# A gated cross-attention block with a quantised MLP on one core: keys projected ahead into the MLP's banks, the last group's MLP in the attention's banks, smaller steps, a new order

## The chip, the cores and the metric

One of the cores of a Trainium2 chip runs the whole kernel. The time is the device time of one execution in microseconds (us); lower is better. Profile times count from the start of the profiled span.

## The reference

32 batches, each of 128 query rows by 128 features, attend to a context of 120 rows, and an MLP of 128 to 512 to 128 features with inputs, weights and hidden values rounded to 8 bits follows. Both parts stand behind a layer norm and are added through a gate, the tanh of a scalar.

```python
x = x + tanh(g_xattn[0]) * xattn(layernorm(x), ctx, ctx, mask, W1, b1, W2, b2)
x = x + tanh(g_ffn[0])   * ffn(layernorm(x), w1, b1, w2, b2)
# xattn: qp = (q W1' + b1) W2' + b2, kp likewise from ctx;
#        softmax(qp kp' / sqrt(128) + mask) times ctx (the values are the context itself)
# ffn:   h = relu(quant(quant(x) quant(w1)' + quant(b1))); out = quant(h) quant(w2)' + quant(b2)
```

## The kernel before, in words

A tile is one batch: 128 rows by 128 features. The 32 tiles go in nine groups (`TILES`, two tiles in the first and the last, four in the others). The two projections are folded into one matrix `Mk` at the start, so that only the keys are projected. For each group the work passes through this line of steps (in brackets the engine and the line of the profile):

- `stats1` (VectorE, L600 to L605), `roots` (GpSimd, L349, the power -0.5 of the variance), `normalise_pool` or `normalise_dve` (GpSimd L357, VectorE L616, one instruction per tile);
- `transpose_x` (TensorE L429, into the PSUM bank `bank_T`) and `copy_xT` (ScalarE L553);
- `project_keys` (TensorE L416, two passes over 480 columns, into `bank_H[0]` for the first group and `bank_T` for all others) and `copy_keys` (ScalarE L548);
- `scores` (TensorE L439, into `bank_S`), `row_maxima` (VectorE L647, which adds the mask too), `exponentials` (ScalarE L559);
- `transpose_probs` (TensorE L448, into `bank_A`), `copy_probsT` (ScalarE L566), `attend` (TensorE L455, into `bank_A` again), `residual` (VectorE L659);
- `stats2`, `roots`, `quantise_pool` or `quantise_dve` (L365, L672), `transpose_xq` (TensorE L470, into the first half of `bank_H[0]`), `copy_xqT` (ScalarE L571);
- `hidden` (TensorE L481, four chunks, chunk c into `bank_H[c]`), `relu0` to `relu3` (ScalarE L580 or VectorE L682, one chunk each; the list `RELU_ON_ACT` says how many of a group's four go to ScalarE);
- `mlp_out` (TensorE: L491 writes a base into `bank_O`, L496 adds the four chunks in the order 0, 1, 2, 3), `result` (VectorE L690) and the group's output transfer (queue of SyncE, L323).

All eight PSUM banks are taken: T, S, A, O and four H. A step that writes a bank waits until the last content was read. `transpose_x(g)` waits until the keys of its group were copied out of `bank_T`, `project_keys(g)` waits until the transposed x of the group before was; `transpose_xq(g)` waits for relu 0 of the group before, as both use `bank_H[0]`, and `hidden` of each chunk for that chunk's relu of the group before.

Each engine runs its steps strictly in the order in which they were issued. That order is written out by hand: `schedule` sorts an engine's steps by the numbers in the table `DUE` (they are due times, used as sort keys alone). Four steps of a group, such as the four tiles of `scores`, are issued as one block. Loads (`LOADS`) are issued at the start, one on ScalarE's queue and 14 on SyncE's; the nine outputs follow on SyncE's queue in the order of groups.

At the start TensorE runs `OPENING` = 30 matmuls on zeros (`keep_warm`, L382); the list `FILLERS`, which can put more of them between steps, is empty. Buffers `xn`, `kpT` and the others between steps are rings of four groups.

Of the kernel before, what the change touches and what calls it, by code (L numbers as in the profile page):

```python
# [7 lines left out]
ALU = mybir.AluOpType  # L8
# [25 lines left out]
HBYTES_DVE = 2  # L34
LOADS = ['a', 'x0', 'm k0', 'x1', 'k1 v0', 'x2', 'k2 x3', 'w', 'v1 x4 k3', 'x5 v2', 'k4 x6 v3', 'k5 x7 v4',
 'k6 x8 v5', 'k7 v6', 'k8 v7 v8']
ACT_LOADS = [0]
OPENING = 30
FILLERS = []

DUE = dict(
    fold_mm1=[426],
    spread_gates=[503],
    transpose_x=[650, 1013, 1426, 1803, 2184, 2570, 3071, 3712, 4533],
    fold_mm2=[645],
    project_keys=[790, 821, 1244, 1559, 1941, 2358, 2806, 3386, 4283],
    scores=[912, 1158, 1715, 2025, 2410, 2962, 3597, 4080, 4640],
    transpose_probs=[1070, 1610, 2129, 2527, 3136, 3543, 4026, 4550, 4989],
    attend=[1296, 1846, 2270, 2718, 3298, 3750, 4195, 4698, 5088],
    fold_base=[1494],  # L50
    transpose_xq=[2112, 2675, 3109, 3684, 4167, 4613, 5006, 5373, 5655],
    hidden=[2222, 2857, 3438, 3956, 4314, 4786, 5253, 5535, 5813],
    mlp_out=[2614, 3174, 3838, 4406, 4862, 5142, 5395, 5666, 5918],
    copy_xT=[729, 1093, 1495, 1877, 2254, 2673, 3282, 4015, 4597],
    gate=[757],
    copy_ident=[789],
    copy_keys=[861, 942, 1356, 1696, 2114, 2491, 3001, 3532, 4355],
    negate_mask=[896],
    exponentials=[1018, 1544, 1963, 2304, 2792, 3381, 3864, 4389, 4895],
    copy_probsT=[1144, 1750, 2198, 2616, 3225, 3643, 4121, 4625, 5037],  # L60
    scale_weights=[1180],
    copy_base=[1926],
    copy_xqT=[2168, 2743, 3332, 3757, 4235, 4682, 5129, 5471, 5753],
    relu0=[2455, 2944, 3587, 4064, 4540, 4839, 5300, 5582, 5850],
    relu2=[2545, 3112, 3700, 4178, 0, 4971, 5414, 5696, 5921],
    relu1=[2581, 3055, 3807, 4284, 4731, 5072, 5357, 5639, 5885],
    relu3=[0, 3169, 0, 0, 0, 0, 0, 0, 0],
    stats1=[420, 617, 785, 1026, 1373, 1556, 1801, 2829, 3063],
    fold_cp1=[520],
    fold_cp2=[751],  # L70
    normalise_dve=[0, 915, 0, 0, 0, 0, 2504, 3286, 0],
    row_maxima=[986, 1275, 1931, 2272, 2739, 3337, 3793, 4252, 4773],
    reciprocals=[1157, 1770, 2353, 2820, 3147, 3588, 4047, 4765, 5129],
    residual=[1504, 2012, 2401, 2960, 3418, 3874, 4333, 4817, 5203],
    stats2=[1686, 2141, 2563, 3156, 3662, 4056, 4634, 4932, 5345],
    split_base=[2116],
    relu_dve3=[2362, 0, 3596, 4186, 4502, 5137, 5429, 5647, 5905],
    quantise_dve=[0, 2530, 0, 0, 0, 0, 0, 0, 5519],
    result=[2700, 3522, 3981, 4568, 5063, 5279, 5557, 5839, 6020],
    relu_dve2=[0, 0, 0, 0, 4437, 0, 0, 0, 0],  # L80
    roots=[521, 766, 1005, 1287, 1660, 1760, 1860, 2197, 2298, 2711, 3113, 3304, 3810, 4092, 4204, 4782, 5080, 5446],
    normalise_pool=[600, 875, 1114, 1487, 2025, 2398, 2811, 3404, 4304],
    widen_weights=[1387],
    quantise_pool=[1939, 2570, 2941, 3490, 3920, 4390, 4892, 5190, 5524],
    rstd1=[521, 766, 1005, 1387, 1487, 2304, 2825, 3327, 3887],
    rstd2=[1760, 2586, 2925, 3427, 3786, 4156, 4646, 5127, 5556],
    relu_dve0=[2395, 3042, 3646, 4067, 4557, 4860, 5142, 5580, 5848],
    relu_dve1=[2431, 3099, 3760, 4181, 4727, 4973, 5198, 5637, 5883],
)


class Share(list):


    def before(self, g):
        return sum(self[:g])
# [6 lines left out]
def flamingo_gated_block(nc, feed, rows, out, D, K, HID):  # L103
    P = feed.shape[0]
    B = sum(TILES)
    G = len(TILES)
    START = [sum(TILES[:g]) for g in range(G + 1)]
# [4 lines left out]

    XN_POOL, XQ_POOL = Share(XN_ON_POOL), Share(XQ_ON_POOL)
    XN_DVE, XQ_DVE = (Share(t - n for t, n in zip(TILES, part)) for part in (XN_ON_POOL, XQ_ON_POOL))
    RELU_ACT = [Share(int(c < n) for n in RELU_ON_ACT) for c in range(C)]
    RELU_DVE = [Share(int(c >= n) for n in RELU_ON_ACT) for c in range(C)]

    with ExitStack() as es:
# [117 lines left out]
        def wait_block(engine, name):  # L236
# [5 lines left out]
        gate_mm, fold_mm, fold_cp, quant8, quantd, w1_up, corr_mm, corr_cp, base_cp = (  # L242
            sem(n) for n in ("gate_mm", "fold_mm", "fold_cp", "quant8", "quantd", "w1_up", "corr_mm",
                                                            "corr_cp", "base_cp"))
# [5 lines left out]
            sem(n) for n in ("xT_out", "kp_out", "exp_done", "pT_out", "xqT_out"))  # L250
        h_act = [sem(f"h_act{c}") for c in range(C)]
# [6 lines left out]

        def wait_chunk(engine, c, g):

            if RELU_ACT[c][g]:
                engine.wait_ge(h_act[c], RELU_ACT[c].before(g + 1))
            else:
                engine.wait_ge(h_dve[c], RELU_DVE[c].before(g + 1))
# [4 lines left out]

        def wait_root(engine, norm, g):  # L270
            engine.wait_ge(rs_done, batch_of[norm, g] + 1)

        def wait_xn(engine, g):

            if XN_POOL[g]:
                engine.wait_ge(xn_pool, XN_POOL.before(g + 1))
            if XN_DVE[g]:
                engine.wait_ge(xn_dve, XN_DVE.before(g + 1))

        def wait_xq(engine, g):  # L280

            if XQ_POOL[g]:
                engine.wait_ge(xq_pool, XQ_POOL.before(g + 1))
            if XQ_DVE[g]:
                engine.wait_ge(xq_dve, XQ_DVE.before(g + 1))

        def tile(j):
            return slice(j * D, (j + 1) * D)

        def of(g, j=None, n=D):  # L290
            if j is None:
                return slice(START[g] * n, START[g + 1] * n)
            return slice((START[g] + j) * n, (START[g] + j + 1) * n)
# [33 lines left out]
        def _(pool):  # L327
# [14 lines left out]
            for i in range(HBYTES_DVE, RING):  # L342
                nc.gpsimd.memset(h16[i][:, :].bitcast(F32), BYTE_PAIR).then_inc(bytes_pool, 1)
# [399 lines left out]
```

## Time and profile before

| | |
|---|---|
| median of 3 runs | 65.33 us (65.17 to 65.5) |
| the profiled execution's own time | 65.13 us |
| its span, first to last instruction | 63.3 us |
| mean granted TensorE clock | 0.969 |
| busy share: TensorE matmul / weight load / VectorE / ScalarE / GpSimd | 89 / 71 / 78 / 77 / 73 % |

The profiled execution's time holds its span and 1.83 us around it; it lies 0.20 us below the median of the runs. A busy share is over the whole span. PE is TensorE's matmuls, PEld its weight loads, DVE VectorE, ACT ScalarE, POOL GpSimd, SP SyncE. A matmul that stands in a queue of others is listed with its whole passage, so that listed matmuls overlap and their mean length is longer than the step from one to the next.

### The profile page before, as it was taken

Reading aid. Unit: us, or ns where it says so; the run is one execution under the profiler, and the core shown is the slowest. Engines: PE = TensorE matmul, PEld = TensorE weight load, DVE = VectorE, ACT = ScalarE, POOL = GpSimd, SP = SyncE. Lnnn points to the kernel's source line nnn. Section 1 sums busy time; section 2 is a strip of 40 time slices with the busy share of each in tenths; the row PEclk is TensorE's granted clock in tenths of the full one; section 3 lists DMA queues with packets and bytes.
Section 4 is the critical chain, followed back from the end, with each engine's and each line's share of the span. In section 5 each row is a group of like instructions: output and inputs, shape, how many; then the busy total and the mean of one; then the engine's idle time right before and its main releaser. Section 6 shows DMA issues by size and latency. Waiting matters only on the chain.

```text
span 63.3 us, 1540 instructions
## 1 busy us (share of the span) xinstructions
PE 56.2 (89%) x476; PEld 44.7 (71%) x481; DVE 49.6 (78%) x210; ACT 49.1 (77%) x137; POOL 46.4 (73%) x96
## 2 busy tenths in 40 slices
PE   3995799897899999999999999999999979898720
PEld 3994447574488887994998599797878867547410
DVE  4798465569977997969996998999996996974730
ACT  0900626994987999999999999999997993969700
POOL 5969789989999989989969908979907979430000
PEclk9999955899999999999999999999999999999998
DMA  0899999999995000002000040040004004214042
GB/s 0 218 303 331 374 405 420 421 427 416 417 414 198 15 0 5 0 0 88 0 10 0 0 160 5 0 166 5 0 0 167 9 0 166 113 53 166 10 166 83
DMA packets 3466, 9.08 MB, mean 143 GB/s; under 512 B 385, under 2 KB 1026, under 8 KB 3458
## 3 DMA queue, kind: packets, MB, share of 16 engines
q1 hardware_dynamic: 3312, 8.85, 37.2%
q10 hardware_dynamic: 146, 0.13, 0.6%
q8 instruction: 4, 0.07, 0.4%
q14 instruction: 4, 0.03, 0.1%
HBM read 6.88 MB, written 2.10 MB: 142 GB/s over the span
## 4 chain that ended last, share of the span: by engine, by line
PE 51%; ACT 28%; DMA 9%; another core or an unknown queue 2%; SPq 2%; issue 2%; DVE 1%; ACTq 1%
ACT h L580 10%; PE bank_S L439 10%; PE bank_A L455 9%; DMA feed_sb<-in_feed 9%; PE bank_T L416 8%; ACT pr L559 7%; PE bank_O L496 7%; PE bank_H L481 5%; PE bank_T L429 5%; PE bank_A L448 4%; ACT xaT L553 2%; ACT prT L566 2%; PE bank_H L470 2%; SPq L312 2%
## 5 line engine op out<-in xcount | busy, mean ns | idle before, releaser
L349 POOL TENSOR_TENSOR rs<-ve,half 128x4 f32<-128x4 f32 (+1 forms) x18 | 16.9, 940 | 7.7 <-DVE nm L605 7.7
L580 ACT ACTIVATE h<-bank_H,fb_q 128x512 int8<-128x512 f32 (+1 forms) x27 | 16.5, 648 | 2.5 <-remote 1.5
L365 POOL TENSOR_SCALAR xq<-feed_sb,nm,rs 128x128 int8<-128x128 f32 x30 | 13.2, 454 | 0.6 <-POOL rs L349 0.2
L600 DVE BATCH_NORM_STATS2 st<-feed_sb 128x6 f32<-128x256 f32 x32 | 12.2, 418 | 1.4 <-DMA feed_sb<-in_feed 1.4
L559 ACT ACTIVATE pr<-sc,mn 128x120 f32<-128x120 f32 x32 | 12.3, 397 | 0.5 <-DVE mn L647 0.5
L357 POOL TENSOR_SCALAR xn<-feed_sb,nm,rs 128x128 f32<-128x128 f32 x28 | 12.2, 446 | 0.3
L659 DVE SCALAR_TENSOR_TENSOR feed_sb<-bank_A,rec,feed_sb 128x128 f32<-128x128 f32 x32 | 9.1, 342 | 2.3 <-PE bank_A L455 2.1
L439 PEld LDWEIGHTS bank_S<-kpT,xaT 128*128 128x128 f32 x64 | 8.7, 200 | 2.2 <-issue 1.7
L455 PE MATMUL bank_A<-feed_sb,prT 120*128 120x128 f32 x64 | 9.1, 281 | 0.3 <-ACT prT L566 0.3
L439 PE MATMUL bank_S<-kpT,xaT 128*128 128x120 f32 x64 | 9.2, 286 | 0.2 <-ACT xaT L553 0.2
L496 PE MATMUL bank_O<-w_q,h 128*128 128x128 bf16 x128 | 9.1, 219 | 0.2
L553 ACT ACTIVATE xaT<-bank_T 128x512 f32<-128x512 f32 (+1 forms) x9 | 5.0, 554 | 5.1 <-PE bank_T L429 5.1
L647 DVE CUSTOM_DVE_ANT_0 sc<-bank_S,mask_neg 128x120 f32<-128x120 f32 x32 | 7.2, 277 | 2.1 <-PE bank_S L439 2.1
L455 PEld LDWEIGHTS bank_A<-feed_sb,prT 120*128 120x128 f32 x64 | 7.9, 191 | 1.1 <-ACT prT L566 0.7
L690 DVE SCALAR_TENSOR_TENSOR y_sb<-bank_O,tg_out,feed_sb 128x512 f32<-128x512 f32 (+1 forms) x9 | 6.2, 689 | 3.0 <-PE bank_O L496 3.0
L416 PE MATMUL bank_T<-feed_sb,Mk 128*128 128x480 f32 (+1 forms) x16 | 8.2, 595 | 0.3 <-ACT xaT L553 0.2
L496 PEld LDWEIGHTS bank_O<-w_q,h 128*128 128x128 bf16 x128 | 7.5, 98 | 0.7 <-ACT h L580 0.7
L481 PE MATMUL bank_H<-xqT,w_q 128*128 128x512 bf16 (+1 forms) x31 | 7.3, 352 | 0.3
L559 ACT ACTIVATION_READ_ACCUMULATOR pr<-sc,mn 128x1 f32 x32 | 6.5, 202 | 0.0
L682 DVE TENSOR_SCALAR h<-bank_H,fb_q 128x512 int8<-128x512 f32 (+1 forms) x9 | 6.0, 682 | 0.1
L548 ACT ACTIVATE kpT<-bank_T,wk_neg 128x480 f32<-128x480 f32 (+1 forms) x8 | 5.0, 629 | 1.2 <-PE bank_T L416 1.1
L429 PE MATMUL bank_T<-ident,xn 128*128 128x128 f32 x32 | 5.6, 297 | 0.4 <-ACT kpT L548 0.4
(72 smaller groups left out, 80.4 us busy)
## 6 DMA issues: line engine op xcount, KB each, us to landing
feed_sb<-in_feed SPq DMA_DIRECT2D x3, 752.0 KB, 10.4
out_y<-y_sb SPq DMA_DIRECT2D x7, 256.0 KB, 2.0
feed_sb<-in_feed SPq DMA_DIRECT2D x2, 496.0 KB, 10.0
feed_sb<-in_feed SPq DMA_DIRECT2D x1, 624.0 KB, 12.8
feed_sb<-in_feed SPq DMA_DIRECT2D x1, 514.0 KB, 7.3
feed_sb<-in_feed SPq DMA_DIRECT2D x2, 256.0 KB, 4.7
feed_sb<-in_feed SPq DMA_DIRECT2D x1, 512.0 KB, 9.3
feed_sb<-in_feed SPq DMA_DIRECT2D x1, 504.0 KB, 14.0
```

Of the source, the lines that this page charges most:

```text
L349: nc.gpsimd.tensor_tensor(rs[:, cols], ve[:, cols], half[:, 0:cols.stop - cols.start], ALU.pow).then_inc(rs_done, 1)
L357: nc.gpsimd.tensor_scalar(xn[g % RING][:, tile(j)], x_of(g, j), nm1[:, of(g, j, 1)], rs[:, root_cols(1, g, j)], ALU.add, ALU.mult).then_in ...
L365: nc.gpsimd.tensor_scalar(low_byte(xq16[g % RING], tile(j)), x_of(g, j), nm2[:, of(g, j, 1)], rs[:, root_cols(2, g, j)], ALU.add, ALU.mult ...
L416: nc.tensor.matmul(bank_of_keys(g)[:, cols(g, K)], Mk[:, :], fed(f"k{g}"), start=True, stop=True).then_inc(kp_ready, 1)
L439: mm = nc.tensor.matmul(bank_S[:, j * K:(j + 1) * K], xaT[g % RING][:, tile(j)], kpT[g % RING][:, j * K:(j + 1) * K], start=True, stop=True)
L455: mm = nc.tensor.matmul(bank_A[:, tile(j)], prT[g % RING][:, tile(j)], v_of(g, j), start=True, stop=True)
L481: nc.tensor.matmul(bank_H[c][:, cols(g)], w1_q[:, c * P:(c + 1) * P], xqT[g % RING][:, cols(g)], start=True, stop=True).then_inc(h_ready, 1)
L496: mm = nc.tensor.matmul(bank_O[:, tile(j)], h16[g % RING][:, at].bitcast(BF16), w2_q[:, c * D:(c + 1) * D], start=False, stop=(j == TILES[ ...
L559: nc.scalar.activation(pr[i][:, j, :], sc[i][:, j, :], ACT.Exp, scale=-1.0, bias=mn[:, of(g, j, 1)], accum_out=den[:, of(g, j, 1)]).then_i ...
L580: nc.scalar.activation(low_byte(h16[g % RING], hcols(c, g)), bank_H[c][:, cols(g)], ACT.Relu, bias=fb1_q[:, c:c + 1]).then_inc(h_act[c], 1)
L600: nc.vector.bn_stats(st[:, at:at + 6], x_pair(g, j)).then_inc(st_done, 1)
L659: nc.vector.scalar_tensor_tensor(out=x_of(g, j), in0=bank_A[:, tile(j)], scalar=rec[:, of(g, j, 1)], in1=x_of(g, j), op0=ALU.mult, op1=ALU ...
```

## The change

What it does, part by part:

1. **Banks of the keys.** The keys of groups 0 to 3 are projected into `bank_H[0]`, `[3]`, `[1]`, `[2]`, which hold no hidden chunk yet. Only the keys of groups 4 to 8 go through `bank_T`.
2. **Fillers.** 25 instead of 30 matmuls on zeros at the start, then 26 behind the first fold matmul, 4 behind the first transposed probabilities, 2 ahead of `fold_base`. The gates' small matmul goes behind the second fold and into `bank_S`.
3. **The last group's MLP.** Its chunks 0 and 1 go to `bank_A` and `bank_S`, 2 and 3 to `bank_H[0]` and `[1]`, its output to `bank_T`.
4. **Step size.** Scores, maxima, exponentials, transposed probabilities, attend and residual go by pairs of tiles; normalise and quantise by single tiles; hidden and output by chunks, and the base of the output is a step of its own (`out_base`).
5. **Who does what.** VectorE normalises 11 tiles (4 before), quantises 3 (2) and does 10 relus (9); GpSimd and ScalarE do the rest. `xn` and `kpT` are no rings any more.
6. **Order.** A new `DUE` table, ranks instead of times, for all four engines.

The diff, cut to its core:

```diff
-RING = 4
-XN_ON_POOL = [2, 3, 4, 4, 4, 4, 3, 2, 2]
-XQ_ON_POOL = [2, 3, 4, 4, 4, 4, 4, 4, 1]
-RELU_ON_ACT = [3, 4, 3, 3, 2, 3, 3, 3, 3]
+XN = 'PPPPVPVVVVPPPVPVPVVPPPVPPPPPPVPP'
+XQ = 'PPPPPPPPVPPPPPPPPPPPVPPPPPVPPPPP'
+RELU = ['VAAA', 'AAAV', 'AVAV', 'AAVA', 'AAVA', 'AAAA', 'AAVA', 'AAVA', 'VVAA']
+KEYS_IN_H = 4
+MLP_BANKS = 4
+XQ_BANK = 'H0'
-OPENING = 30
-FILLERS = []
+OPENING = 25
+FILLERS = [26, 4, 2]
...
+    fold_mm1=[10],
+    keep_warm0=[15],
+    fold_mm2=[20],
+    spread_gates=[30],
+    transpose_x=[40, 80, 130, 180, 260, 390, 550, 770, 1030],
+    project_keys=[50, 60, 90, 150, 220, 310, 470, 640, 950],
+    scores=[70, 110, 120, 170, 210, 250, 270, 360, 400, 520, 580, 670, 700, 820, 850, 1090],
+    transpose_probs=[100, 190, 200, 290, 300, 410, 430, 560, 570, 680, 690, 860, 870, 1050, 1060, 1210],
+    keep_warm1=[105],
+    attend=[140, 230, 240, 340, 350, 480, 490, 620, 630, 760, 800, 960, 970, 1120, 1130, 1260],
+    keep_warm2=[155],
+    fold_base=[160],
+    transpose_xq=[280, 450, 600, 780, 910, 1100, 1230, 1340, 1430],
+    hidden0=[320, 510, 660, 840, 1020, 1160, 1280, 1380, 1470],
+    hidden1=[330, 540, 750, 890, 1040, 1170, 1290, 1440, 1480],
+    out_base=[370, 650, 830, 980, 1150, 1270, 1370, 1490, 1560],
...
+    mlp_out1=[530, 720, 880, 1080, 1220, 1300, 1390, 1520, 1590],
+    negate_mask=[10],
+    gate=[20],
+    copy_xT=[30, 80, 120, 150, 210, 300, 390, 490, 620],
+    copy_keys=[40, 60, 110, 170, 180, 250, 350, 450, 570],
...
+    copy_xqT=[230, 320, 400, 500, 580, 650, 710, 760, 790],
+    relu2=[280, 440, 510, 0, 0, 720, 0, 0, 830],
+    relu1=[290, 420, 0, 590, 640, 690, 750, 800, 0],
+    relu3=[330, 0, 0, 600, 670, 730, 770, 810, 820],
+    relu0=[0, 370, 470, 530, 610, 680, 740, 780, 0],
...
         def bank_of_keys(g):
-
-            return bank_H[0] if g == 0 else bank_T
...
+        KEY_BANKS = [bank_H[0], bank_Q if MLP_BANKS < C else bank_H[3], bank_H[1], bank_H[2]]
...
+            return KEY_BANKS[g % C] if g < KEYS_IN_H else bank_T
...
+        def turn(c, g):
+
+            return C * g + c if g < LAST else C * g + c - 2
+
+        def hidden_ps(c, g):
+            bank = (bank_A, bank_S)[c] if g == LAST and c < 2 else bank_H[turn(c, g) % MLP_BANKS]
+            return bank[:, 0:TILES[g] * D]
+
+        def out_ps(g):
+            return (bank_O if g < LAST else bank_T)[:, 0:TILES[g] * D]
...
             def transpose_x(g):
...
-                    elif j == 0:
-                        pe.wait_ge(kp_out, g + 1)
...
+                    if t == START[g]:
+                        wait_bank_T()
+                        in_T.append((xT_out, g + 1))
...
+            def scores(p):
+                g = GROUP[p]
+                if HALF[p] == 0:
+                    pe.wait_ge(xT_out, g + 1)
+                    pe.wait_ge(kp_out, g + 1)
+                if g and HALF[p] == 0:
                     pe.wait_ge(masked, START[g])
...
+                elif p == 0:
+                    pe.wait_ge(gated, 1)
+                for t in (2 * p, 2 * p + 1):
...
+            def row_maxima(p):
+                dve.wait_ge(s_ready, FIRST[GROUP[p] + 1])
```

## Rows read from the trace of the kernel before

**Rows 1.** The page of the profile: busy time, and TensorE's granted clock in 40 slices

```profile
PE 56.2 (89%) x476; PEld 44.7 (71%) x481; DVE 49.6 (78%) x210; ACT 49.1 (77%) x137; POOL 46.4 (73%) x96
...
PEclk9999955899999999999999999999999999999998
```

**Rows 2.** Busy time in three stages: stretch, its length, engines' busy us (instructions), clock

```profile
7.84:17.70 9.86, 9.07 (x40) 5.67 (x40) 6.98 (x36) 7.41 (x23) 9.16 (x19) 0.83 1.02 418
17.70:44.10 26.40, 26.23 (x229) 22.62 (x233) 23.59 (x118) 25.61 (x75) 22.86 (x43) 1.00 0.16 60
44.10:60.30 16.20, 14.62 (x163) 11.21 (x165) 13.14 (x38) 13.59 (x34) 8.37 (x16) 1.00 0.18 67
```

**Rows 3.** The chain of work that ended last, one group's turn: start us, us, what

```profile
34.63 0.81 PE bank_T L416 x2
...
35.49 0.81 PE bank_H L481 x3
...
37.85 0.44 PE bank_T L429 x4
...
39.41 0.89 PE bank_O L496 x16
```

**Rows 4.** The same chain, pieces of the first stage

```profile
2.09 5.61 DMA feed_sb<-in_feed
...
7.84 1.62 PE bank_T L416 x2
9.46 0.86 PE bank_S L439 x4
...
14.89 0.64 PE bank_T L429 x4
...
16.15 1.51 ACT pr L559 x8
...
18.03 0.90 PE bank_S L439 x8
```

**Rows 5.** Half microseconds of the start, columns as in Rows 2

```profile
5.50:6.00 0.50, 0.14 (x1) 0.14 (x2) 0.50 (x2) 0.00 (x0) 0.45 (x2) 1.00 1.10 371
...
8.00:8.50 0.50, 0.50 (x2) 0.15 (x2) 0.13 (x1) 0.37 (x2) 0.50 (x2) 0.67 1.06 412
...
11.00:11.50 0.50, 0.50 (x3) 0.17 (x1) 0.50 (x2) 0.50 (x5) 0.50 (x3) 0.50 1.02 416
```

**Rows 6.** Timeline of TensorE (start, length, instruction, count): first keys, keys at full clock, fourth group's scores

```profile
7.01 0.67 PE L416 MATMUL bank_H<-feed_sb,Mk 128*128 128x240 f32 x2 [0.19 <-DVE wk_neg L634]
...
13.07 0.98 PE L416 MATMUL bank_T<-feed_sb,Mk 128*128 128x480 f32 x2
...
20.96 1.04 PE L439 MATMUL bank_S<-kpT,xaT 128*128 128x120 f32 x8
```

**Rows 7.** The opening's matmuls (length ns min/median/max, first and last start); weight loads of the folds

```profile
L382 PE MATMUL bank_H<-zeros_h x30: 289/314/314, 1.0 to 4.0; 128*128 128x128 bf16 x30
...
4.05 0.55 PEld L389 LDWEIGHTS bank_H<-feed_sb 128*128 128x128 f32 x2
...
5.86 0.30 PEld L393 LDWEIGHTS bank_H<-Wc 128*128 128x128 f32 x2 [0.75 <-DVE Wc L627]
```

**Rows 8.** Timeline of ScalarE, four instructions that it stood still for (in brackets)

```profile
15.55 0.60 ACT L553 ACTIVATE xaT<-bank_T 128x512 f32<-128x512 f32 x1 [0.81 <-PE bank_T L429]
...
53.55 1.84 ACT L580 ACTIVATE h<-bank_H,fb_q 128x512 int8<-128x512 f32 x3 [1.08 <-remote]
...
56.35 1.85 ACT L580 ACTIVATE h<-bank_H,fb_q 128x512 int8<-128x512 f32 x3 [0.48 <-PE bank_H L481]
...
59.02 1.20 ACT L580 ACTIVATE h<-bank_H,fb_q 128x256 int8<-128x256 f32 x3 [0.56 <-PE bank_H L481]
```

**Rows 9.** Groups of instructions by shape: count, busy us, mean ns of one, idle before

```profile
L580 ACT ACTIVATE h<-bank_H,fb_q 128x256 int8<-128x256 f32 x6 | 2.5, 473 | 0.6 <-PE bank_H L481 0.6
...
L616 DVE TENSOR_SCALAR xn<-feed_sb,st,rs 128x128 f32<-128x128 f32 x4 | 1.3, 340 | 0.0
```

More of the change, by code:

```diff
@@ L37 @@
+XN = 'PPPPVPVVVVPPPVPVPVVPPPVPPPPPPVPP'
[4 more added lines that the diff above has]
+XQ_BANK = 'H0'
+LOADS = ['a', 'x0', 'm k0', 'x1', 'k1 v0', 'x2', 'k2 x3', 'w', 'v1 x4 k3', 'x5 v2', 'k4 x6 v3',
+         'k5 x7 v4', 'k6 x8 v5', 'k7 v6', 'k8 v7 v8']
 ACT_LOADS = [0]
-OPENING = 30
-FILLERS = []
+OPENING = 25
+FILLERS = [26, 4, 2]
 DUE = dict(
[L42 to L88, printed above, removed]
-)
@@ L92 @@
-class Share(list):
-    def before(self, g):
-        return sum(self[:g])
+    fold_mm1=[10],
[7 more added lines that the diff above has]
+    keep_warm1=[105],
@@ L111, in flamingo_gated_block @@
     SM_SCALE = float(D) ** -0.5
[L113 to L116, printed above, removed]
+    PAIRS = B // 2
+    GROUP = [g for g in range(G) for _ in range(TILES[g] // 2)]
+    FIRST = [START[g] // 2 for g in range(G + 1)]
+    HALF = [p - FIRST[GROUP[p]] for p in range(PAIRS)]
     with ExitStack() as es:
@@ L257, in flamingo_gated_block, with on_act @@
             sem(n) for n in ("ve1_done", "ve2_done", "rs_done", "xn_pool", "xq_pool"))
+        def on_act(c, g):
+            return RELU[g][c] == "A"
         def wait_chunk(engine, c, g):
[L261 to L264, printed above, removed]
+            n = sum(on_act(c, i) == on_act(c, g) for i in range(g + 1))
+            engine.wait_ge((h_act if on_act(c, g) else h_dve)[c], n)
         def root_cols(norm, g, j=None):
@@ L398, in spread_gates @@
                 pe.wait_ge(consts, 3)
-                nc.tensor.matmul(bank_O[:, 0:2], ones[:, :], row_sb[:, 0:2], start=True, stop=True).then_inc(gate_mm, 1)
+                nc.tensor.matmul(bank_S[:, 0:2], ones[:, :], row_sb[:, 0:2], start=True, stop=True).then_inc(gate_mm, 1)
             def fold_base():
@@ L430, in transpose_x @@
                 mm.then_inc(xT_ready, 1)
-            def scores(g):
-                pe.wait_ge(xT_out, g + 1)
-                if g == 0:
-                    pe.wait_ge(kp_out, 1)
-                else:
-                    pe.wait_ge(masked, START[g])
-                for j in range(TILES[g]):
-                    mm = nc.tensor.matmul(bank_S[:, j * K:(j + 1) * K], xaT[g % RING][:, tile(j)],
-                                          kpT[g % RING][:, j * K:(j + 1) * K], start=True, stop=True)
-                mm.then_inc(s_ready, 1)
@@ L469, in transpose_xq, with hidden, stage @@
                         wait_chunk(pe, 0, g - 1)
-                    mm = nc.tensor.transpose(xqT_ps[:, tile(j)], xq16[g % RING][:, tile(j)].bitcast(BF16), ident_h[:, :])
+                    mm = nc.tensor.transpose(xqT_ps[:, tile(t)], xq16[g % RING][:, tile(t)].bitcast(BF16), ident_h[:, :])
                 mm.then_inc(xqT_ready, 1)
-            def hidden(g):
-                pe.wait_ge(xqT_out, g + 1)
-                for c in range(C):
-                    if g == 0 and c == 0:
+            def hidden(c):
+                def stage(g):
+                    if g == 0:
@@ L477, in hidden @@
                         pe.wait_ge(w1_up, 1)
-                        pe.wait_ge(fold_cp, 5)
-                    elif g and c:
-                        wait_chunk(pe, c, g - 1)
-                    nc.tensor.matmul(bank_H[c][:, cols(g)], w1_q[:, c * P:(c + 1) * P], xqT[g % RING][:, cols(g)],
-                                     start=True, stop=True).then_inc(h_ready, 1)
-            def mlp_out(g):
+                    if g == LAST and c < 2:
+                        pe.wait_ge(x2_done, B)
+                    elif turn(c, g) < MLP_BANKS:
+                        pe.wait_ge(kp_out, keys_before(bank_H[turn(c, g)]))
+                    else:
+                        before, of_group = (turn(c, g) - MLP_BANKS) % C, (turn(c, g) - MLP_BANKS) // C
+                        wait_chunk(pe, before, of_group)
@@ L485, in mlp_out, with out_base @@
+                    pe.wait_ge(xqT_out, g + 1)
+                    nc.tensor.matmul(hidden_ps(c, g), w1_q[:, c * P:(c + 1) * P], xqT[g % RING][:, cols(g)],
+                                     start=True, stop=True).then_inc(h_up[c], 1)
+                return stage
+            def out_base(g):
                 if g == 0:
@@ L504, in _ @@
                      transpose_probs=transpose_probs, attend=attend, transpose_xq=transpose_xq,
-                     hidden=hidden, mlp_out=mlp_out)
+                     out_base=out_base, **{f"hidden{c}": hidden(c) for c in range(C)},
+                     **{f"mlp_out{c}": mlp_out(c) for c in range(C)})
         @block.scalar
@@ L586, in _ @@
                      copy_xT=copy_xT, copy_keys=copy_keys, exponentials=exponentials, copy_probsT=copy_probsT,
-                     copy_xqT=copy_xqT, **{f"relu{c}": (relu(c), RELU_ACT[c]) for c in range(C)})
+                     copy_xqT=copy_xqT, **{f"relu{c}": (relu(c), [on_act(c, g) for g in range(G)]) for c in range(C)})
         @block.vector
```

395 lines of the change are left out of this document (229 added, 166 removed).

## The prediction, made before the changed kernel ran

> **What bounds the kernel now.** I read the page first: TensorE is busy 89% of the span, the other three 73 to 78%, and its granted clock dips early [rows 1]. An average over the span hides stages, so I cut it in three [rows 2]. From 7.84 to 17.70 ScalarE works 7.41 of 9.86 us; the loads still run and the groups start up. From 17.70 to 44.10 TensorE is idle for 0.17 us of 26.40 and ScalarE for 0.79. From 44.10 to 60.30 ScalarE idles 2.61 of 16.20 us and TensorE 1.58. So there are losses at the start and the end, and next to none between.
>
> Is TensorE at its limit in the middle, or only listed as busy? The chain of waits shows one group's turn, from the keys at 34.63 to the end of the output matmuls at 39.41 + 0.89 = 40.30: 5.67 us, nine pieces of TensorE on end without a wait [rows 3]. In it 2 passes over 480 key columns take 0.81 us, so 1.19 columns per ns, and four transposes of 128 columns 0.44, so 1.16. Two steps of different shape run at the same rate; that is an array which streams without holes. The middle can therefore lose time but hardly win any.
>
> Here a rule of the Trainium skill speaks the other way (Perfetto Trace Analysis, Identifying the Most-Contended Engine): matmul busy time is a poor measure of headroom, and the share of weight loads should be taken. By that the middle has 26.40 - 22.62 = 3.78 us of slack. The trace does not bear it out here: the weight loads leave time because the matmul passes are longer than they are, and the chain has no hole. It is a rival below.
>
> **The first stage.** The chain starts with the load that lands at 7.70 [rows 4]; no load is moved, changed or issued in another order, so this start stays. What follows, part by part.
>
> *Fillers and clock.* In 5.50 to 6.00 TensorE works 0.14 of 0.50 us, and later the granted clock falls to 0.67 and then 0.50 (1.2 of 2.4 GHz) until after 11 us [rows 5]. Two pieces of the chain run in it: the second group's keys, 1.62 us, against 0.98 for the same step at full clock, and four of the scores, 0.86, where eight take 0.90 at full clock [rows 4, 6]. If the fillers hold the clock, that is 0.64 + 0.41, some 1.0 us; if they do not, 0.
>
> The 26 fillers come behind the first fold matmul, where the engine waits for VectorE anyway. Their price: the 30 of the opening started from 1.0 to 4.0, about 0.104 us each, and the output matmuls, alike in shape, take 0.89 / 16 = 0.056 each at full clock [rows 3, 7]. So 26 cost between 1.45 and 2.7 us. The weight loads of the first fold take 0.55 / 2, those of the second 0.30 / 2 [rows 7]: in between the engine became quick, so I take 3 slow and 23 quick ones, 1.6 us. From 4.60, when those loads of the first fold end, that lasts until 6.2, and the second fold, at 5.86 before, comes 0.3 late. The first keys, two passes that took 0.67 us from 7.01 [rows 6] with their overlap, then start at 7.3 and are through the array by about 7.7, when the load of the next keys lands. That load is the cover, and I cost the fillers at 0; at the upper end the second fold is 1.4 late, and about 1.1 us of that passes the cover. Five fewer opening matmuls end the opening 0.5 us sooner, and the fold still waits for its load: 0. The 4 and 2 later fillers (6 x 0.056 = 0.3 us) lie where the engine stands for ScalarE in this stage: 0. The gates' matmul and their tanh move, and the first scores newly wait for the tanh; with them the whole TensorE queue would wait. ScalarE stood still before its first copy, so the tanh is done long before: 0.
>
> *Keys in the H banks.* At 14.89 the third group's transposes stood behind the copy of its keys out of `bank_T`, and ScalarE then waited 0.81 us for them [rows 8]; the chain goes through this place [rows 4]. With the keys in `bank_H[1]` they need not wait: 0.8 us saved. What is late next is ScalarE's own list, as copies, weights and exponentials then run back to back.
>
> *Halved scores and early transposes.* Before, TensorE did the scores of group 2 from 18.03, after the exponentials at 16.15 to 17.66 [rows 4]. Now half of them and the transposes of group 3 stand ahead of the transposed probabilities: 0.45 + 0.44 = 0.9 us of work goes into time in which TensorE waits.
>
> *VectorE's share.* It gets 7 more normalise instructions at 340 ns, one more quantise (also about 0.34) and one relu of 256 columns more, about 0.47 by ScalarE's row for that shape [rows 9], 3.2 us in all. Eight of its 11 tiles to normalise lie in the first stage or just behind, where it works 6.98 of 9.86 us [rows 2]. They stand ahead of the row maxima of group 1 and 2. Their bounds are 0, if they all fall in its idle 2.9 us, and 8 x 0.34 = 2.7, if all delay the maxima. The tiles of group 2 would have come from GpSimd at about the same time, so the idle time is nearer; I take 0.5 us. GpSimd loses 8 instructions and gains none; it bounds nothing then.
>
> First stage: 1.0 + 0.8 + 0.9 - 0.5 = 2.2 us won.
>
> **The middle.** The number of TensorE's matmuls per group stays, ScalarE has one relu of 256 columns less (0.47) [rows 9]. Both are full, so each new wait costs what it lasts. The smaller steps let TensorE pass between halves, but the row maxima still wait for both halves of a group, and `bank_S` is one. I take 0.3 us lost, between -0.5 (ScalarE's 0.79 partly won) and the rival's 4.4.
>
> **The last stage.** Before, the loop of a group was relu 0, transposes, a copy, hidden, relu 0 again, with the copy queued behind relus 1 and 2; ScalarE stood still for 1.08, 0.48 and 0.56 us on it [rows 8]. Now `copy_xqT` of group 7 stands ahead of relu 3 of group 6, that of group 8 ahead of relus 1 and 3 of group 7, and the last group's first two chunks wait for no relu of group 7, as they have banks A and S. Its four relus are split two and two between ScalarE and VectorE (three and one before), which takes 0.47 off ScalarE's end. If all went well, 1.08 + 0.48 + 0.56 + 0.47 = 2.6; nothing won is the other end, where the chunks only wait elsewhere. Two relus behind such a copy last 1.84 x 2 / 3 = 1.2 us and cover the way through hidden, for which ScalarE stood still 0.7 us on average of the three, so it is nearer the top, but quantising on GpSimd has to be on time too: I take 1.4. The outputs keep their order on SyncE's queue; the last result and its transfer stay as they are.
>
> **Sum.** 2.2 - 0.3 + 1.4 = 3.3 us off the profiled execution's own 65.13, so 61.8; this execution lies 0.20 below the median, so 62.0 against 65.33. As a check, ScalarE's idle time from 7.84 to 60.30 would go from 2.45 + 0.79 + 2.61 = 5.85 [rows 2] to some 3 us; that leaves room for waits of the new order.
>
> **Rivals.**
>
> 1. *The halved scores stall the middle; slower.* Between the two halves of a group's scores other work stands, so maxima, exponentials and everything behind come that much later, and TensorE meets transposes of probabilities that are not ready. Between the halves stand, for groups 2 to 7, by the pieces of the chain (four transposes 0.44, a hidden chunk or an output chunk about 0.22 [rows 3]): 0.88, 0.44, 0.88, 1.32, 0.44, 0.44, together 4.4 us. If each is paid in full, the 3.6 us of start and end become a loss of 0.8: 66.1. It decides from 0.6 us per group. For it: TensorE has no idle time in which to wait [rows 2]. Against it: exponentials queue behind ScalarE's other work and rarely wait for the maxima. Chance 0.12.
> 2. *The end stays.* The waits of ScalarE at the end move to the relus on VectorE or to GpSimd's last quantise. Then only the first stage counts: 2.2 - 0.3, so 63.4. For it: the line of steps of the last group is as long as before. Against it: the banks A and S. Chance 0.15.
> 3. *The clock falls as before.* 1.0 us less won: 63.0. For it: between 6.2 and 7.8 TensorE still has gaps. Against it: it is busy almost without a break from 4.05 to 6.2. Chance 0.08.
> 4. *VectorE takes over as the bound.* Its 49.6 us [rows 1] become 52.8, in a span of 60 almost 90%, and the maxima come late everywhere; the gain is used up: 65.2. For it: 23.59 of 26.40 in the middle already [rows 2]. Against it: most of its new work lies at the start. Chance 0.07.
> 5. *The middle shortens too.* By the share of weight loads 3.78 us more: 58.2. Against it: ScalarE's 0.79 us. Beside it stands the skill's rule above. Chance 0.03.
>
> **How the numbers follow.** The forecast, 61 to 63 us, has the rest, 0.55. Faster by over 0.5% (what a measurement of this kernel can tell from no change; 0.33 us): the forecast and rivals 2, 3 and 5, 0.81. Within 0.5%: rival 4, 0.07. Slower: rival 1, 0.12. The range ends below where stages one and three win nearly all that their bounds hold (2.7 + 2.3 = 5.0, so 60.3) and above at 65.0, so that it takes in rivals 2 and 3; left out are 1 and 5 and half of 4, 0.19.
>
> **What would show it.** Right: a granted clock of 1.00 from 8 to 12 us, keys of group 1 in about 0.98; no wait of the copy of x for transposes at about 13 to 15 us; the scores of the fourth group some 2 us earlier than at 20.96 [rows 6]; TensorE's idle time in the middle under 0.5 us; ScalarE's stands of 1.08, 0.48 and 0.56 down to about 1 in all. Wrong: clock 0.50 again after 8 us; holes of several tenths in TensorE ahead of transposed probabilities in every group (rival 1); ScalarE waiting for maxima in the middle (rival 4); ScalarE standing still for 2 us or more between its relus at the end (rival 2).

## The result and the profile after

The changed kernel takes 61.54 us (median of 4 runs, 61.27 to 61.72). Run beside it, the kernel before took 65.41 us (4 runs, 65.17 to 65.67). The ratio is 0.940 [0.935, 0.946]: 3.9 us less, where 3.3 were forecast. One caution goes with this: executions of the kernel before differ among themselves (63.79 to 65.86 us in 54 of them, beside the experiments) more than those of the changed one (61.22 to 61.8 in ten), and like against like, with those alone that lie within 1.5% of their kernel's shortest, the ratio is 0.962 [0.957, 0.966], some 2.4 us.

The profiled execution took 61.27 us, its span is 59.4 us, the mean granted clock 0.995. The page after, busy time, granted clock and shares of the chain of waits:

```profile
PE 54.9 (92%) x508; PEld 45.7 (77%) x508; DVE 52.0 (87%) x219; ACT 49.0 (82%) x136; POOL 43.2 (73%) x88
...
PEclk9999999999999999999999999999999999999998
...
PE 47%; DVE 20%; ACT 13%; DMA 7%; POOL 4%; issue 2%; SPq 1%; DVEq 1%
```

The dip of the clock in [rows 1] is gone. VectorE's share rose from 78 to 87%, most of it in the first stage, as the windows show (columns as in [rows 2]; two half microseconds answer to [rows 5]):

```profile
7.84:17.70 9.86, 9.81 (x66) 7.09 (x65) 9.61 (x52) 9.09 (x26) 9.05 (x16) 1.00 1.01 414
17.70:41.00 23.30, 22.91 (x209) 20.36 (x209) 22.85 (x110) 22.85 (x76) 19.72 (x37) 1.00 0.16 58
41.00:57.00 16.00, 15.27 (x174) 12.10 (x173) 14.04 (x42) 14.33 (x30) 8.40 (x16) 1.00 0.22 83
8.00:8.50 0.50, 0.50 (x5) 0.33 (x4) 0.50 (x3) 0.34 (x3) 0.50 (x2) 1.00 1.04 418
11.00:11.50 0.50, 0.50 (x5) 0.50 (x6) 0.50 (x3) 0.50 (x2) 0.50 (x1) 1.00 0.97 392
```

From 7.84 to 17.70 three engines do more than before: TensorE 9.81 us for 9.07, with 26 more matmuls, ScalarE 9.09 for 7.41, and VectorE, which is now full there, 9.61 for 6.98. GpSimd does a little less, 9.05 for 9.16. The chain of waits says the same: in the first stage it passes from VectorE to GpSimd's roots and back (start us, us, what):

```profile
6.77 1.03 POOL rs L389
...
8.17 0.69 DVE st L679 x2
...
10.73 1.05 POOL rs L389
...
14.73 0.69 DVE st L679 x2
...
18.74 1.04 DVE feed_sb L737 x4
19.91 0.62 PE bank_A L502 x4
```

This is one execution. In another of the same kernel (61.60 us, among the experiments) the fillers last longer, the chain runs through them and the first keys, and it passes to VectorE only from 10.13 on:

```profile
4.46 2.38 PE bank_O L421 x26
...
10.13 0.69 DVE st L679 x2
```

The timeline of TensorE (start, length, instruction, count):

```profile
4.25 1.62 PE L421 MATMUL bank_O<-zeros_h 128*128 128x128 bf16 x26
5.71 0.44 PE L439 MATMUL bank_H<-Wc 128*128 128x128 f32 x2
...
6.93 1.48 PE L468 MATMUL bank_H<-feed_sb,Mk 128*128 128x240 f32 x4
8.24 0.63 PE L493 MATMUL bank_S<-kpT,xaT 128*128 128x120 f32 x4
...
18.09 0.60 PE L493 MATMUL bank_S<-kpT,xaT 128*128 128x120 f32 x4
```

Fillers, second fold, then the keys of groups 0 and 1 on end, through by 8.41; before, the second of these ended at 7.84 + 1.62 = 9.46 [rows 4]. The fourth group's scores begin at 18.09 instead of 20.96 [rows 6]: 2.87 us earlier.

The timeline of ScalarE (in brackets the idle time before an instruction) answers to [rows 8]:

```profile
13.39 0.57 ACT L631 ACTIVATE xaT<-bank_T 128x512 f32<-128x512 f32 x1
...
15.57 0.60 ACT L631 ACTIVATE xaT<-bank_T 128x512 f32<-128x512 f32 x1
...
47.96 0.48 ACT L643 ACTIVATE prT<-bank_A,tg 120x256 f32<-120x256 f32 x1
...
48.78 2.46 ACT L661 ACTIVATE h<-bank_H,fb_q 128x512 int8<-128x512 f32 x4
51.23 0.59 ACT L648 CAST xqT<-bank_H 128x512 bf16<-128x512 int8 x1
51.71 1.35 ACT L661 ACTIVATE h<-bank_H,fb_q 128x512 int8<-128x512 f32 x2
53.52 0.37 ACT L648 CAST xqT<-bank_H 128x256 bf16<-128x256 int8 x1 [0.45 <-PE bank_H L531]
53.79 2.00 ACT L661 ACTIVATE h<-bank_H,fb_q 128x512 int8<-128x512 f32 x4
```

The copy of the third group's x, at 13.39, has no wait in front of it, where it had 0.81. The last group's copy of probabilities starts at 47.96, before at 50.94: 2.98 earlier, so the middle added 0.1 us to what the first stage won. At the end one stand of 0.45 us is left of 1.08, 0.48 and 0.56. The timeline of VectorE has the last two results:

```profile
55.80 0.75 DVE L770 SCALAR_TENSOR_TENSOR y_sb<-bank_O,tg_out,feed_sb 128x512 f32<-128x512 f32 x1 [0.30 <-PE bank_O L573]
56.47 0.48 DVE L770 SCALAR_TENSOR_TENSOR y_sb<-bank_T,tg_out,feed_sb 128x256 f32<-128x256 f32 x1
```

The last ends at 56.47 + 0.48 = 56.95, before at 61.20: 4.25 us earlier. The span is only 3.9 shorter: from the last result to the end it is 2.45 us now and was 2.1. The two results now end 0.4 us apart, before 1.5, so the last two transfers follow each other closely; an experiment below bears on that. By places: 2.87 in the first stage, 0.1 in the middle, 4.25 - 2.98 - 0.35 = 0.9 at the end, 3.9 in all.

### The profile page after: what moved, and what is told of

Read it like the earlier page. It is cut to its first block, busy times and chain, and to the rows that moved or that the text cites. A ratio compares the mean times of both kernels' runs of the same rounds, so it can differ in the third digit from the quotient of the medians.

```text
span 59.4 us, 1621 instructions
## 1 busy us (share of the span) xinstructions
PE 54.9 (92%) x508; PEld 45.7 (77%) x508; DVE 52.0 (87%) x219; ACT 49.0 (82%) x136; POOL 43.2 (73%) x88
## 4 chain that ended last, share of the span: by engine, by line
PE 47%; DVE 20%; ACT 13%; DMA 7%; POOL 4%; issue 2%; SPq 1%; DVEq 1%
PE bank_O L573 11%; PE bank_H L547 10%; DVE st L679 8%; PE bank_A L511 7%; DMA feed_sb<-in_feed 7%; ACT pr L636 5%; PE bank_A L502 5%; PE bank_S L493 5%; POOL rs L389 4%; DVE sc L723 3%; PE bank_O L561 3%; DVE feed_sb L737 3%; ACT h L661 3%; PE bank_H L531 3%; ACT prT L643 2%; PE bank_T L468 2%
## 5 line engine op out<-in xcount | busy, mean ns | idle before, releaser
L661 ACT ACTIVATE h<-bank_H,fb_q 128x512 int8<-128x512 f32 (+1 forms) x26 | 15.7, 661 | 0.0
L547 PE MATMUL bank_H<-xqT,w_q 128*128 128x512 bf16 (+1 forms) x34 | 10.9, 360 | 0.0
L493 PE MATMUL bank_S<-kpT,xaT 128*128 128x120 f32 x64 | 9.8, 279 | 0.0
L394 POOL TENSOR_SCALAR xn<-feed_sb,nm,rs 128x128 f32<-128x128 f32 x21 | 9.4, 455 | 0.4
L511 PEld LDWEIGHTS bank_A<-feed_sb,prT 120*128 120x128 f32 x64 | 8.4, 191 | 1.4 <-ACT prT L643 0.8
L770 DVE SCALAR_TENSOR_TENSOR y_sb<-bank_O,tg_out,feed_sb 128x512 f32<-128x512 f32 (+1 forms) x8 | 5.7, 713 | 1.4 <-PE bank_O L573 1.4
L421 PE MATMUL bank_O<-zeros_h 128*128 128x128 bf16 x57 | 5.1, 260 | 1.0 <-POOL zeros_h L364 1.0
L643 ACT ACTIVATE prT<-bank_A,tg 120x512 f32<-120x512 f32 (+1 forms) x9 | 5.8, 644 | 0.2
L421 PEld LDWEIGHTS bank_O<-zeros_h 128*128 128x128 bf16 x57 | 4.7, 121 | 1.5 <-POOL zeros_h L364 1.0
L502 PE MATMUL bank_A<-ident,pr 128*120 128x128 f32 x32 | 5.2, 277 | 0.4 <-DVE feed_sb L737 0.2
```

The costliest lines, as they stand in the source:

```text
L394: nc.gpsimd.tensor_scalar(xn[:, t * D:(t + 1) * D], x_of(t), nm1[:, t:t + 1], root_of(1, t), ALU.add, ALU.mult).then_inc(xn_pool, 1)
L421: nc.tensor.matmul(bank_O[:, P:2 * P], zeros_h[:, :], zeros_h[:, :], start=True, stop=True)
L493: mm = nc.tensor.matmul(bank_S[:, j * K:(j + 1) * K], xaT[g % RING][:, tile(t)], kpT[:, t * K:(t + 1) * K], start=True, stop=True)
L511: mm = nc.tensor.matmul(bank_A[:, tile(t)], prT[g % RING][:, tile(t)], v_of(t), start=True, stop=True)
L547: nc.tensor.matmul(hidden_ps(c, g), w1_q[:, c * P:(c + 1) * P], xqT[g % RING][:, cols(g)], start=True, stop=True).then_inc(h_up[c], 1)
L661: nc.scalar.activation(low_byte(h16[g % RING], hcols(c, g)), hidden_ps(c, g), ACT.Relu, bias=fb1_q[:, c:c + 1]).then_inc(h_act[c], 1)
```

## The experiments

The theory: the prediction's terms, each part paying where it was put. Its rivals are named run by run. A time is the median of six executions where no other number is given. The changed kernel itself, run again beside the joined halves and the split result, took 61.58 us (61.22 to 61.8), and these two are compared with that; the others are compared with its 61.54, or with a control where one is named. The kernel before, run beside all of them, had medians of 64.91, 65.07 and 65.06 us.

**No fillers.**

```diff
-OPENING = 25
-FILLERS = [26, 4, 2]
+OPENING = 30
+FILLERS = [0, 0, 0]
```

> The changed kernel without its 32 fillers (30 opening matmuls as before). Theory (the fillers hold the clock, worth about 1.0 us): the granted clock falls to 0.50 again at about 8 us, the keys of group 1 take about 1.6 us, and the time is 61.5 + 1.0 = 62.5 us. Rival (the clock hardly counts, since VectorE and the loads set the pace of the first stage): the clock falls, but the time stays within 0.3 us of 61.5.

Measured: 61.12, 61.37, 62.51, 63.51, 63.63 and 63.71 us, median 63.01: 1.5 over the changed kernel by medians. The profiled execution is that of 63.63. TensorE's weight loads in its timeline:

```profile
5.94 0.50 PEld L439 LDWEIGHTS bank_H<-Wc 128*128 128x128 f32 x2 [1.34 <-DVE Wc L703]
...
7.66 1.35 PEld L468 LDWEIGHTS bank_H<-feed_sb,Mk 128*128 128x128 f32 x4
...
10.90 0.87 PEld L479 LDWEIGHTS bank_T<-ident,xn 128*128 128x128 f32 x4
11.75 0.55 PEld L468 LDWEIGHTS bank_H<-feed_sb,Mk 128*128 128x128 f32 x2
...
13.27 0.86 PEld L493 LDWEIGHTS bank_S<-kpT,xaT 128*128 128x128 f32 x7
```

Against these, weight loads from the same timeline of the changed kernel:

```profile
5.65 0.30 PEld L439 LDWEIGHTS bank_H<-Wc 128*128 128x128 f32 x2
...
6.93 0.70 PEld L468 LDWEIGHTS bank_H<-feed_sb,Mk 128*128 128x128 f32 x4 [0.23 <-DVE Mk L708]
...
11.80 0.47 PEld L479 LDWEIGHTS bank_T<-ident,xn 128*128 128x128 f32 x4
```

The same instructions take up to twice as long until past 11.75: 1.35 / 4 = 0.34 us each against 0.70 / 4 = 0.18 for the key loads. In place of the fillers the engine stood 1.34 us before the second fold. This is the lower level, and what rival 3 describes, though the windows of this run list a clock of 1.00. Its page has no row of the clock at all, so that 1.00 need not be a reading. What follows: fillers are worth nothing in the shortest executions and up to 2.2 us in others (63.71 against 61.54). What they buy is a time that hardly differs from one execution to the next.

**Fillers alone, in the kernel before.**

```diff
-OPENING = 30
-FILLERS = []
+OPENING = 25
+FILLERS = [26]
...
+    keep_warm0=[427],
```

> The kernel before with one part alone: 25 opening matmuls and 26 fillers behind the first fold matmul. Theory (the clock is worth 1.0 us by itself): granted clock 1.00 from 8 to 12 us, keys of group 1 in about 1.0 us instead of 1.62, 65.4 - 1.0 = 64.4 us. Rival (the clock only counts together with the new order, as the list of ScalarE hides it in the old one): 65.1 to 65.5 us.

Measured: 64.46 us (12 runs, 63.74 to 65.19), 0.45 under the kernel before by medians; ratio of like executions 1.005 [0.998, 1.011]. That is the time which the theory named, but from a lower start: 0.45 us was won, not 1.0. The profiled one took 65.18, and its weight loads show what held it up:

```profile
4.05 2.92 PEld L383 LDWEIGHTS bank_H<-zeros_h 128*128 128x128 bf16 x26
...
7.39 0.30 PEld L394 LDWEIGHTS bank_H<-Wc 128*128 128x128 f32 x2
```

Here 26 fillers took 2.92 us, just over the prediction's upper price of 2.7; the second fold came at 7.39 instead of 5.86 [rows 7], and the first keys at 8.27 instead of 7.01. The keys of group 1 took 1.04 us instead of 1.62, but ended at 9.82 instead of 9.46. Fillers alone can thus cost what they give. In the changed kernel's profile they took 1.61, the value that the prediction chose, but in the execution of 61.60 us it was 2.63, and over the eleven profiles with these 26 fillers 1.55 to 2.93.

2.92 / 26 = 0.112 and 1.61 / 26 = 0.062 us lie near the two steps of 106.7 and 55.6 ns that the Trainium skill gives for matmuls of 128 columns at 1.2 and 2.4 GHz (TensorE: Matmul & The Clock Gate, Wait — 56ns, not 53.3ns?); the trace agrees to within 12%. In the 2.63 us both levels stand: of the fillers' weight loads 6 are listed per half microsecond from 4.6 to 6.1 us and 9 in the next; in the 1.61 us it is 11 from 4.6 on.

**Keys 1 to 3 through `bank_T` again**, and its control. `copy_keys` of group 3 has to come earlier for this, so the control is the changed kernel with that alone.

```diff
-KEYS_IN_H = 4
+KEYS_IN_H = 1
...
-    copy_keys=[40, 60, 110, 170, 180, 250, 350, 450, 570],
+    copy_keys=[40, 60, 110, 145, 180, 250, 350, 450, 570],
```

> The changed kernel with the keys of groups 1 to 3 in bank_T again, and the copy of group 3's keys ahead of the copy of its x, as that bank then needs. Theory (banks worth 0.8 us or more): ScalarE stands still for transposes of x again, 61.5 + 0.8 = 62.3 us or up to 63.0, as three groups now wait and not one. Rival (VectorE paces the first stage, so the waits for the bank are hidden): within 0.3 us of the control.

> Control for the run with the keys in bank_T: the changed kernel with its banks, and only the copy of group 3's keys moved ahead of the copy of group 3's x on ScalarE. Theory: the copy takes 0.6 us in front of x and the probabilities, which ScalarE makes up later; 61.5 to 61.9 us. Rival (ScalarE's order at this place is critical): 62.1 us or more.

Measured: 65.35 us (64.86 to 66.67), and the control 61.37 (61.13 to 61.55): 4.0 us. Timeline of TensorE, keys through `bank_T` (the execution of 66.67 us):

```profile
11.52 1.04 PE L468 MATMUL bank_T<-feed_sb,Mk 128*128 128x480 f32 x2 [0.84 <-ACT xaT L631]
...
15.64 0.63 PE L479 MATMUL bank_T<-ident,xn 128*128 128x128 f32 x4 [1.69 <-ACT kpT L626]
```

Now TensorE waits for copies out of `bank_T`, and works 6.33 of 9.86 us in the first stage instead of 9.81. The new order issues transposes early; with one bank for all they hold up everything behind them. Behind the holes the granted clock of this execution falls to 0.50 between 18 and 21 us, which may be part of its 1.3 us over the median.

**The keys' banks alone, in the kernel before**, old order, with waits to match.

```diff
-            return bank_H[0] if g == 0 else bank_T
+            return [bank_H[0], bank_H[3], bank_H[1], bank_H[2]][g] if g < 4 else bank_T
```

> The kernel before with one part alone: the keys of groups 0 to 3 in the H banks, the old order kept. Theory (the one wait of 0.8 us at the third group's x goes, and the chain runs through it): 0.8 us faster than the kernel before. Rival (the bank pays only with the new order; GpSimd's tiles and the old list of ScalarE come next at once): within 0.3 us of the kernel before.

Measured: 63.84 us (12 runs, 63.6 to 65.1), 1.2 under the kernel before by medians; ratio of like executions 0.998 [0.994, 1.003]. In its profile (63.83 us) the clock does not dip, the fourth group's scores start at 19.14, and ScalarE still stands 0.23 us for the third group's transposes. The shares of its chain of waits show what came next:

```profile
PE 49%; POOL 29%; ACT 9%; issue 4%; DVE 4%; ACTq 1%; POOLq 0%
```

With that wait gone the chain runs through GpSimd's roots and tiles from 6.84 until past 26 us; in the kernel before GpSimd had no piece of it. As the rival had it, GpSimd's tiles come next. So in the old order the banks don't beat the kernel before at its best; the median moves because more executions come near that best. TensorE's early keys now run on end (four passes from 7.00 in 1.48 us), which may be what keeps the clock; bank and clock could not be told apart in this run.

**Half scores and early transposes put back** behind the transposed probabilities, for groups 2 and 3 alone.

```diff
-    transpose_x=[40, 80, 130, 180, ...
+    transpose_x=[40, 80, 130, 203, ...
-    scores=[70, 110, 120, 170, 210, ...
+    scores=[70, 110, 120, 201, 202, ...
```

> The changed kernel with both halves of group 2's scores and group 3's transposes of x put behind group 1's transposed probabilities, the place that they had before. Theory (0.9 us of work was drawn into time in which TensorE waits): 61.5 + 0.6 to 1.0 us. Rival (VectorE's list sets the maxima of group 2 anyway): within 0.3 us of 61.5.

Measured: 62.69 us (62.52 to 63.32), 1.1 over the changed kernel; ScalarE's timeline has the copy of group 3's x, which starts at 15.57 without a wait in the changed kernel, behind a wait for the transposes:

```profile
17.97 0.60 ACT L631 ACTIVATE xaT<-bank_T 128x512 f32<-128x512 f32 x1 [1.75 <-PE bank_T L479]
```

The term of 0.9 holds, a little small.

**Halves joined.** The second half of each group's scores stands right behind the first, groups 2 to 7.

```diff
-    scores=[70, 110, 120, 170, 210, 250, 270, 360, 400, 520, 580, 670, 700, 820, 850, 1090],
+    scores=[70, 110, 120, 170, 171, 250, 251, 360, 361, 520, 521, 670, 671, 820, 821, 1090],
```

> The changed kernel with the second half of each group's scores right behind the first half (groups 2 to 7). Theory (the work between the halves costs nothing, as exponentials queue behind ScalarE's other work): within 0.3 us of 61.5, or up to 0.4 slower where transposes of x now come later. Rival (work between the halves delays the maxima, some 0.7 us per group, and was only outweighed): faster by 0.5 us or more.

Measured: 62.38 us (62.13 to 62.72), 0.8 slower, more than either side expected. Rival 1 of the prediction had it that work between the halves costs up to 4.4 us. It gains instead: joined, TensorE's weight loads wait 1.4 us for copied probabilities instead of 0.8 (0.8 in both profiles of the changed kernel). These waits are smaller than the loss; the rest of it was not traced.

**Four tiles (6 to 9) normalised on GpSimd again**, ahead of the roots of group 3.

```diff
-XN = 'PPPPVPVVVVPPPVPVPVVPPPVPPPPPPVPP'
+XN = 'PPPPVPPPPPPPPVPVPVVPPPVPPPPPPVPP'
```

> The changed kernel with the four tiles of group 2 normalised on GpSimd, right behind their roots, instead of VectorE. Theory one (VectorE's larger share cost time, 0.5 us in the prediction): VectorE is free for the maxima 1.3 us sooner, 61.0 to 61.3 us. Theory two (the move to VectorE was itself a gain, as GpSimd is full in the first stage): the roots and tiles of groups 3 and 4 come 1.8 us later, 62.0 us or more.

Measured: 63.11 us (62.97 to 63.56), 1.5 slower. Timeline of GpSimd, this run:

```profile
10.38 1.76 POOL L394 TENSOR_SCALAR xn<-feed_sb,nm,rs 128x128 f32<-128x128 f32 x4
12.11 1.00 POOL L389 TENSOR_TENSOR rs<-ve,half 128x4 f32<-128x4 f32 x1
...
14.12 0.61 POOL L407 CAST w_q<-mp 128x512 bf16<-128x512 int8 x1
```

and in the changed kernel:

```profile
10.73 1.04 POOL L389 TENSOR_TENSOR rs<-ve,half 128x4 f32<-128x4 f32 x1 [0.33 <-DVE nm L684]
...
12.77 0.60 POOL L407 CAST w_q<-mp 128x512 bf16<-128x512 int8 x1
```

The four tiles stand ahead of the next group's roots and of the widening of the MLP's weights, which come 1.4 us late each. VectorE then stands 2.56 us for these roots, ahead of the maxima of group 2, and TensorE 1.36 us for the bias that follows the weights:

```profile
13.15 0.35 DVE L692 TENSOR_SCALAR xn<-feed_sb,st,rs 128x128 f32<-128x128 f32 x1 [2.56 <-POOL rs L389]
...
15.26 0.38 PE L454 MATMUL bank_O<-w_q,less_base 128*64 128x128 bf16 x4 [1.36 <-POOL fb_q L410]
```

This run's chain of waits goes through the four tiles, the roots and VectorE's instruction at 13.15. In the new order GpSimd is the late engine of the first stage once it has these tiles, and taking them off it was a gain, not the price of one.

**Last group's MLP back in the H banks and `bank_O`.**

```diff
-            return C * g + c if g < LAST else C * g + c - 2
+            return C * g + c
...
-            return (bank_O if g < LAST else bank_T)[:, 0:TILES[g] * D]
+            return bank_O[:, 0:TILES[g] * D]
```

> The changed kernel with the last group's MLP where it was: its four chunks in the H banks (each waits for that chunk's relu of group 7) and its output in bank_O (waits for the result of group 7). Theory (the new banks carry part of the end): the last result comes behind result 7 plus its own output matmuls, and chunk 1 waits for a relu of ScalarE, 61.5 + 0.7 to 1.2 us. Rival (the banks change nothing, the gain at the end comes from the order of the copies): within 0.3 us of 61.5.

Measured: 62.53 us (62.28 to 62.64): 1.0 slower, as expected. In its profile the last two results end 1.3 us apart, and the span ends 2.15 us after the last, where it was 2.45 with 0.4 us between them.

**Copies of the last two groups behind the relus again.**

```diff
-    copy_xqT=[230, 320, 400, 500, 580, 650, 710, 760, 790],
+    copy_xqT=[230, 320, 400, 500, 580, 650, 710, 775, 815],
```

> The changed kernel with ScalarE's copies of the quantised x of groups 7 and 8 moved behind the relus of the group before, as in the old order. Theory (a copy ahead of two relus hides the way through hidden): ScalarE stands still for about 0.6 us behind each of the two copies, 61.5 + 0.7 to 1.3 us. Rival (VectorE or TensorE ends last anyway): within 0.3 us of 61.5.

Measured: 63.97 us (12 runs, 63.46 to 64.22): 2.4 slower, twice what was expected. Timeline of ScalarE:

```profile
51.75 0.69 ACT L661 ACTIVATE h<-bank_H,fb_q 128x512 int8<-128x512 f32 x1 [0.42 <-PE bank_H L547]
...
53.47 0.69 ACT L661 ACTIVATE h<-bank_H,fb_q 128x512 int8<-128x512 f32 x1 [0.56 <-PE bank_H L547]
54.84 1.27 ACT L661 ACTIVATE h<-bank_H,fb_q 128x512 int8<-128x512 f32 x2 [0.68 <-PE bank_H L547]
...
57.39 0.84 ACT L661 ACTIVATE h<-bank_H,fb_q 128x256 int8<-128x256 f32 x2 [1.02 <-PE bank_H L547]
```

The stands of [rows 8] are back, 2.68 us in all.

**Result 7 in two halves**, each with its own transfer, to win back the 0.35 us of the queued transfers (beside `copy_keys` of group 3 early).

> A version meant to beat the changed kernel: the copy of group 3's keys ahead of group 3's x, and the result of group 7 in two halves with a transfer each, so that the first half leaves about 0.3 us sooner and less is queued ahead of the last group's transfer. Theory (the last two transfers, which now follow each other closely, cost 0.35 us): 61.2 us, 0.2 to 0.3 below the changed kernel of the same call. Rival (issuing one transfer more takes back what the split gives): within 0.15 us of it.

Measured: 61.43 us (61.09 to 61.89), 0.15 under the changed kernel, within the spread of both. From the last result to the end it is 2.35 us in its profile, so 0.1 of the 0.35 came back. No version tried clearly beats the changed kernel.

## Why the prediction came out, step by step

- **Clock: mechanism right, size too small.** 1.0 was priced from two slow pieces. The clock reads 1.00 from 8 to 12 us as foretold, and the weight loads of the keys have the short length, 0.18 us. By the medians without fillers it is 1.5, in single executions 0 to 2.2; in the profile without fillers most steps up to 11.75 run slow, not two. Of the 3.9 us, about 3.9 - 2.4 = 1.5 is likely a clock that no longer differs between executions, by the two ratios above; this split is argued from them and not from one run.
- **Fillers at no cost: the 1.6 us was luck, the cover was better than thought.** The profile has 1.61 and the second fold at 5.71. In the execution of 61.60 us the fillers took 2.63, the keys' weight loads began at 7.64 instead of 6.93, and it was 0.33 us longer than the profiled one. The prediction let about 1.1 us pass the cover at its upper end of 2.7.
- **Keys in the H banks: the wait went, its price was not its worth.** The 0.81 was saved at the place named. But by itself in the old order it won nothing against the kernel before's best, and in the new order it is worth 4.0, as everything early leans on it.
- **Halved scores: right**, 0.9 against 1.1, and 0.8 for the spread of the halves.
- **VectorE's share: wrong in sign.** The step that failed is "GpSimd loses 8 instructions and gains none; it bounds nothing then", and with it the loss of 0.5. GpSimd's 9.16 of 9.86 us [rows 2] stood in the prediction's own table: it was the busiest engine of the first stage, by a little. It was on no piece of the chain before, but next in line: with the bank's wait gone and its tiles left to it, it holds 29% of the chain. Moving four of the seven tiles back costs 1.5, as VectorE then stands for its roots. What VectorE's new tiles cost by themselves was not measured.
- **First stage in all:** 2.2 forecast, 2.87 measured.
- **Middle:** -0.3 forecast, +0.1 measured. TensorE idles 0.39 of 23.30 us, below the 0.5 named. The holes of rival 1 don't come. The relu that ScalarE loses, named there, is the last group's and belongs to the end alone; the sum did not use it twice.
- **End: mechanism right, 1.4 against 0.9.** Banks (1.0) and early copies (2.4) both carry it. "The last result and its transfer stay as they are" missed that the last two results would end close together: 0.35 given back. The likely reason is that their transfers meet; the 2.45, 2.15 and 2.35 us from the last result to the end fit it, but no run shows it alone.
- **Rivals.** 2 is out: the stands went. 3 is, by their times, what the kernel without fillers does in most executions. 4 is half true: VectorE sets the pace of the first stage now, in both executions shown from about 10 us on, but at an earlier time. 5 is out: the middle did not shorten.

The rule that stood beside rival 5, the Trainium skill's share of weight loads (Perfetto Trace Analysis, Identifying the Most-Contended Engine), would still see 23.30 - 20.36 = 2.94 us of slack in the middle. The runs don't bear out that a new order reaches it: TensorE's matmuls fill 22.91 of the 23.30 us. The measurement decides here.

So 3.3 against 3.9 is partly luck of opposite errors: the first stage was 0.7 and the middle 0.4 too low, the end 0.5 too high. Like against like 2.4 us were won, and the terms without the clock come to 3.3 - 1.0 = 2.3, with the same errors in them. Nor do the parts add up: what the six undone parts cost (1.5, 4.0, 1.1, 1.5, 1.0, 2.4) is 11.5 us, three times the gain. Each was undone in an order made for all of them; the price of undoing a part is not what it brings alone, as the keys' banks show at both ends.

## What to carry to other kernels

Price a wait that you remove by what comes next on the other queues, and look in each stage for the engine that is fullest *there*: moving 1.8 us of work off GpSimd was worth 1.5 in the new order, though it was the least busy engine over the span. Test a part in the order it was made for and in the old one; only both tell what it is worth. A kernel whose time differs between executions is compared by all its executions, and work that does nothing but keep TensorE going may pay in steadiness alone.

## What was not expected of the hardware

- The listed granted clock was 1.00 from 7.84 to 17.70 in the run without fillers, whose page has no row of the clock, while weight loads took 0.34 us for 0.18. The length of a repeated weight load was the better sign of the level.
- The same 26 fillers took 1.61 and 2.63 us in two executions of the changed kernel, 2.26 in the control with early keys and 2.92 in the kernel before with fillers. At 2.26, the weight loads of the second fold began at 6.19 and the time was still 61.14 us: the cover held that much.
- With 0.4 us between the last two results the span ended 2.45 us after the last one; with 1.3 and 1.5 us between them it was 2.15 and 2.1.
